# Edge pass of a graph transformer layer: the biases of three projections move from a product of their own into the weights' last row

### What does this kernel compute?

```
def _layernorm(x, axis=-1, eps=1e-05):
    m = jnp.mean(x, axis=axis, keepdims=True)
    v = jnp.var(x, axis=axis, keepdims=True)
    return (x - m) / jnp.sqrt(v + eps)
...
    x = _layernorm(x + _L1_gnn_ref(x, edge_index, edge_attr_128, ...), axis=-1)
    x = _layernorm(x + _L2_gnn_ref(x, L2_gnn_Wq, L2_gnn_bq, ..., edge_index), axis=-1)
...
    def _L2_gnn_ref(x, Wq, bq, Wk, bk, Wv, bv, Wo, bo, ..., edge_index):
        src, tgt = (edge_index[0], edge_index[1])
        Q = (x @ Wq + bq).reshape(n, HEADS, DK)
        K = (x @ Wk + bk).reshape(n, HEADS, DK)
        V = (x @ Wv + bv).reshape(n, HEADS, DK)
        scores = jnp.sum(Q[tgt] * K[src], axis=-1) / math.sqrt(DK)
        ... softmax over the edges of one target, alpha ...
        messages = alpha[:, :, None] * V[src]
        agg = jax.ops.segment_sum(messages, tgt, num_segments=n).reshape(n, HID)
        ...
```

### What was edited?

The last of the 128 transposed features is no longer copied: the copies out of PSUM write 127 rows, and the 128th row of `xsT` and `xdT` is set to one, once, before the first step. Since the features sum to zero, x[127] is minus the sum of the others, so each weight row k < 127 has row 127 subtracted from it, and row 127 itself becomes the bias. Three loads of the weights' row 127 to all partitions (`low`) and four small VectorE operations do this before the first step, and the two ring buffers are filled with ones while the weights are on their way. The bias product and its weight loads go.

```diff
--- before.py
+++ after.py
@@ -537,6 +537,7 @@
         per = 2 if cols <= 256 else G
         nv = {0: 0, 1: 2, 2: 4, 3: 8}[l]
         fill, self.filled = not self.filled, True
+        folds, TOP = l in (2,), D - 1
         Z = NT // ESTEPS
         first = lambda st: st.j * -G + (T - G) if spread else st.j * G
         n_got = 16 * G if spread else 32 * G
@@ -547,6 +548,8 @@
             if l != 3:
                 ws, wd = sb(c2, "ws", [D, cols]), sb(c2, "wd", [D, D])
                 brow = sb(c2, "brow", [128, cols if l else D])
+            if folds:
+                low, ones_set = sb(c2, "low", [128, 3 * D]), sem(pre + "ones_set")
             t1, t2 = sb(c2, "t1", [P, ER, G, D]), sb(c2, "t2", [P, ER, G, 2 * D if l == 1 else D])
             ps_s = self.ps(c2, pre + "ps_s", [128, G, 128])
             ps_d = ps_s if l == 0 else self.ps(c2, pre + "ps_d", [128, G, 128])
@@ -639,6 +642,7 @@
                 W += [(b3[:, k, :], rows_of(a["L1_gnn_b" + n], 128)) for k, n in enumerate("BCE")]
             if l == 2:
                 W += [(brow[:, k * D:k * D + D], rows_of(a["L2_gnn_b" + n], 128)) for k, n in enumerate("kvq")]
+                W += [(low[:, k * D:k * D + D], rows_of(a["L2_gnn_W" + n][TOP, :], 128)) for k, n in enumerate("kvq")]
             with ExitStack() as c3:
                 block = c3.enter_context(nc.Block())
 
@@ -767,8 +771,7 @@
                                 mm(o[:, 0:D], dst_t, wd[:], start=False, stop=False, **kw)
                                 i = mm(o[:, 0:D], eaT[:, slot, k, :], we[:], start=False, stop=True, **kw)
                             if l == 2:
-                                mm(o[:, 0:3 * D], self.e0[:], brow[:], start=True, stop=False, **kw)
-                                mm(o[:, 0:2 * D], src_t, ws[:, 0:2 * D], start=False, stop=False, **kw)
+                                mm(o[:, 0:2 * D], src_t, ws[:, 0:2 * D], start=True, stop=False, **kw)
                                 i = mm(o[:, 2 * D:3 * D], dst_t, wd[:], start=False, stop=True, **kw)
                             if l == 3:
                                 mm(o[:, 0:408], src_t, ws[:], start=True, stop=False, **kw)
@@ -794,7 +797,10 @@
                     def evac(st):
                         st.freed(act, prod, ER, per)
                         st.ready(act, tr_s)
-                        A.copy(xsT[:, st.slot(ER)], ps_s[:, :, 0:P]).then_inc(ev_s, 1)
+                        if folds and st.peeled and st.j == 0:
+                            act.wait_ge(ones_set, 1)
+                        rows = TOP if folds else 128
+                        A.copy(xsT[0:rows, st.slot(ER)], ps_s[0:rows, :, 0:P]).then_inc(ev_s, 1)
                         if l == 1:
                             st.ready(act, tr_e)
                             A.copy(eaT[:, st.slot(ER)], ps_e[:, :, 0:P]).then_inc(ev_e, 1)
@@ -840,6 +846,13 @@
                 def _(dve):
                     V, ch = nc.vector, Chain(dve, own)
 
+                    def fold(bias, to, k, n):
+
+
+                        lows = low[:, k * D:k * D + n]
+                        ch(V.scalar_tensor_tensor(out=lows, in0=bias, scalar=ident[:, TOP:D], in1=lows, op0=ALU.mult, op1=ALU.subtract))
+                        ch(V.tensor_tensor(to, to, lows, ALU.add))
+
                     def gather_columns(st):
                         if spread and st.has(XR):
                             st.sent(dve, got, n_got)
@@ -865,6 +878,9 @@
 
                     for j in range(XR):
                         gather_columns(Step(0, j, EU))
+                    if folds:
+                        ch(*[V.memset(t[:], 1.0) for t in ((xsT, lone.xT) if l == 1 else (xsT, xdT))])
+                        V.memset(t1[:, 0, 0, 0:1], 0.0).then_inc(ones_set, 1)
                     dve.wait_ge(weights, 16 * len(W))
                     if fill:
                         V.tensor_copy(blank[:], over_tiles(bo[:], Z)).then_inc(fills, 1)
@@ -880,6 +896,9 @@
                     if l == 1:
                         ch(V.tensor_tensor(b3[:, 0, :], b3[:, 0, :], b3[:, 1, :], ALU.add))
                         ch(V.tensor_tensor(brow[:, 0:D], b3[:, 0, :], b3[:, 2, :], ALU.add))
+                    if l == 2:
+                        fold(brow[:, 0:2 * D], ws[:, 0:2 * D], 0, 2 * D)
+                        fold(brow[:, 2 * D:3 * D], wd[:], 2, D)
                     if l != 1:
                         ch(V.memset(ends[:], -BIG))
                     V.memset(t2[:, 0, 0, 0:1], 0.0).then_inc(weights_done, 1)
@@ -888,7 +907,8 @@
                     def evac(st):
                         st.freed(dve, prod, ER, per)
                         st.ready(dve, tr_d)
-                        V.tensor_copy(xdT[:, st.slot(ER)], ps_d[:, :, 0:P]).then_inc(ev_d, 1)
+                        rows = TOP if folds and l == 2 else 128
+                        V.tensor_copy(xdT[0:rows, st.slot(ER)], ps_d[0:rows, :, 0:P]).then_inc(ev_d, 1)
 
                     def heads16(st):
 
```

### Where does the old version spend its time?

How to read it: one execution, slowest core, us unless ns; L and a number is a source line. 1 busy time by engine, 2 the same in 40 slices (tenths; PEclk the granted TensorE clock), 3 DMA queues, 4 the chain that set the end, 5 groups by cost and what they waited for, 6 DMA issues and landing times. The chain is left out here.

```text
span 4879.2 us, 86910 instructions
## 1 busy us (share of the span) xinstructions
PE 3712.1 (76%) x18778; PEld 2707.9 (55%) x18778; DVE 3288.6 (67%) x14129; ACT 2608.9 (53%) x7379; POOL 2454.2 (50%) x2036
## 2 busy tenths in 40 slices
PE   4777747866999866388655279999995899975997
PEld 3666546645777644266543167777773566652443
DVE  5777777765777676266665268888884555568875
ACT  4676756764888743122200057777774666661222
POOL 6888824774444277666468600000002878751655
PEclk9898979988999976699955589999997888887998
DMA  4666634545666565222111223333322555541332
GB/s 137 186 184 182 181 93 130 147 116 140 198 190 190 164 177 159 66 72 69 41 25 30 60 72 90 89 88 88 87 67 64 139 153 148 149 123 50 93 90 65
DMA packets 400598, 559.68 MB, mean 115 GB/s; under 512 B 167859, under 2 KB 184457, under 8 KB 400168
## 3 DMA queue, kind: packets, MB, share of 16 engines
q1 hardware_dynamic: 237120, 439.40, 30.8%
q0 software_dynamic: 161040, 115.30, 10.4%
q10 hardware_dynamic: 2008, 0.78, 0.1%
HBM read 285.65 MB, written 283.18 MB: 117 GB/s over the span
## 5 line engine op out<-in xcount | busy, mean ns | idle before, releaser
L704 POOL DMA_INDIRECT e_xs<-x_after,e_ixs x600 | 731.4, 1219 | 1429.4 <-DVE e_ixd L480 963.9
L490 POOL DMA_INDIRECT x_after<-m_u_o,m_pcols x400 | 478.7, 1197 | 331.5 <-issue 325.3
L1896 PE MATMUL n_ps_v<-n_w,n_hid 128*125 128x128 f32 x3200 | 376.0, 276 | 34.8 <-ACT n_hid L1926 34.8
L1896 PEld LDWEIGHTS n_ps_v<-n_w,n_hid 128*125 128x125 f32 x3200 | 356.9, 188 | 59.2 <-ACT n_hid L1926 59.2
L1926 ACT ACTIVATE n_hid<-n_ps_f,n_b 128x500 f32<-128x500 f32 x400 | 271.0, 678 | 207.5 <-PE n_ps_f L1890 204.7
L490 POOL DMA_INDIRECT out_x<-m_u_o,m_pcols x200 | 239.5, 1198 | 270.5 <-issue 175.4
L1890 PE MATMUL n_ps_f<-n_hT,n_wg 128*128 128x500 f32 x800 | 352.0, 583 | 0.0
L2115 ACT ACTIVATE e_lone_o<-e_lone_o,e_lone_lnnb,e_lone_lnrs 125x128 f32<-125x128 f32 x800 | 326.5, 480 | 0.0
L797 ACT COPY e_xsT<-e_ps_s 128x500 f32<-128x500 f32 x200 | 112.6, 563 | 387.0 <-PE e_ps_s L733 358.1
L490 POOL DMA_INDIRECT agg<-m_o,m_pcols x200 | 244.0, 1220 | 133.3 <-issue 131.7
L704 POOL DMA_INDIRECT e_xs<-in_x,e_ixs x200 | 249.9, 1249 | 65.7 <-issue 59.1
(11 more groups left out here) (424 smaller groups left out, 10850.3 us busy)
## 6 DMA issues: line engine op xcount, KB each, us to landing
e_lone_x<-x_after SPq DMA_DIRECT2D x200, 224.0 KB
xd_rows<-e_xd SPq DMA_DIRECT2D x150, 224.0 KB
m_x<-xd_rows SPq DMA_DIRECT2D x150, 224.0 KB
e_lone_x<-in_x SPq DMA_DIRECT2D x100, 224.0 KB
agg<-e_blank SPq DMA_DIRECT2D x50, 448.0 KB
x_after<-e_lone_x SPq DMA_DIRECT2D x100, 224.0 KB
sums<-m_ro SPq DMA_DIRECT2D x100, 224.0 KB
y_rows<-m_u_o SPq DMA_DIRECT2D x100, 224.0 KB
```

Source lines behind the costliest of these rows:

```text
L490: self.nc.gpsimd.indirect_dma_start(dst, bass.IndirectOffsetOnAxis(cols[:, slot, k:k + 1], 0), ro[:, slot, k, :], None, bounds_check=N_NOD ...
L704: nc.gpsimd.indirect_dma_start(rows[:, slot, k, :], None, x_in, bass.IndirectOffsetOnAxis(ix[:, slot, k:k + 1], 0)).then_inc(got[slot], 16)
L1896: i = mm(ps_v[st.slot(2)][0:P, k, :], hid[:, st.slot(2), f, k, :], w2[:, f, :], start=False, stop=(k == G - 1 and f == F - 1), **kw)
```

### How long did it take before?

| | before |
|---|---|
| kernel time, median of 3 runs | 4891.99 us (4885.12 to 4903.9) |
| the profiled execution's own time | 4880.93 us |
| its span in the profile | 4879.2 us |
| mean granted TensorE clock over the span | 0.87 |
| busy over the span: TensorE, VectorE, ScalarE, GpSimd | 3712.1, 3288.6, 2608.9, 2454.2 us |

### Did it help?

New time over old: 0.9861, so faster.

The changed kernel takes 4825.86 us (median of 6 runs, 4813.4 to 4839.02), the one before 4891.4 us in the same comparison (median of 6, 4885.12 to 4913.38). The ratio is 0.9861, 95% interval 0.9834 to 0.9888: 65.5 us less by the medians, 55 to 81 us less by the interval. The profiled execution of the changed kernel has a span of 4822.8 us and a mean granted TensorE clock of 0.864.

The account below looks back on a forecast made before the run. TensorE was taken to bound layer 2's edge pass, then GpSimd at 6.1 us a step: at most 70 us back, less about 15 for the clock and under 5 for preparation, about 52 gained. Forecast 4840 us, 8 in 10 between 4808 and 4886.

Parts of the forecast that it names:

- TensorE bounds the stage before the change: Layer 2's edge pass: TensorE, busy 84.30 of 100 us at full clock, sets the 7.5 us step.
- the product is 2.6 us a step, half of the product columns: Layer 2's edge pass, TensorE: removing 384 of 768 product columns a tile saves 2.6 us a step.
- not all of it comes back: Layer 2's edge pass: GpSimd's gathers and issue need 6.1 us a step, so at most 1.4 us returns.
- the 4.9 us that the forecast gave TensorE alone: Layer 2's edge pass: the step TensorE alone would allow without the bias product, 7.5 - 2.6 us.
- the clock takes 15 us of it: Layer 2's edge pass: a less busy TensorE loses its full clock, 0.77 assumed, costing about 15 us of gain.
- the 52 forecast: Whole kernel: expected gain of about 52 us after the deductions for clock and preparation.
- TensorE's path at 6.1 us: Layer 2's edge pass: 3.8 us of work at clock 0.77 plus 1.15 us of wait, per step.
- the loads, memsets and folding cost under 5 us: Before the edge pass's first step: new loads, two memsets and four small VectorE operations cost under 5 us.
- it ends slower if the clock falls to 0.50 for the whole stage: Layer 2's edge pass: 8.8 us a step, 65 us more, 4957 us; slower by over 0.5% had chance 0.07.
- the 70 forecast as the most: Layer 2's edge pass: upper limit of the gain, 1.4 us a step over 50 steps.

### Why was the prediction right, and where a size was off?

The forecast was 4840 us with 4808 to 4886 as the range, a gain of 52 us; measured were 4825.86 us and 65.5 us. The main cause is the one that was forecast: the product of the biases was 2.6 us of each 7.5 us step on TensorE, which set the step of layer 2's edge pass, and without it the step falls until GpSimd's gathers set it, at 6.05 us. In the profiles the stage, taken from the edge pass's first weight load to the table load behind it, goes from 392.6 to 316.2 us. With the product put back alone, and all else of the change kept, it took 392.4 us, and the kernel 0.9991 of the time before (0.9965 to 1.0018).

- That TensorE bounds the stage before the change: right. With half of the gathers left out of the kernel before, its stage still took 390.2 us.
- That the product is 2.6 us a step, half of the product columns: right. In the timeline the products of successive tiles followed each other by 1.30 us before (their first weight loads at 2254.61, 2255.91, 2257.20 us) and by 0.65 us after (2207.47, 2208.12, 2208.77 us); four times the difference is 2.6 us.
- That not all of it comes back, since GpSimd needs 6.1 us a step for its four gathers and their issue, so at most 1.4 us a step: right, and this was the step that kept the forecast from about 130 us. After the change 200 gathers followed each other every 1.523 us, 6.09 us for four, with hardly any hold-up. With half of them left out of the changed kernel the step fell to 5.4 us and the stage to 287.2 us; it did not fall to the 4.9 us that the forecast gave TensorE alone, since TensorE's wait for VectorE's multiply was 1.6 us a step there (58.7 us in 37 steps) and not 1.15. With the bias product put back for one tile in four the stage grew by only 4.2 us, since TensorE then had time to spare. VectorE, busy 149.7 us in 33 steps of the changed kernel or 4.5 us a step, stayed under that too.
- That the clock takes 15 us of it, since a TensorE with less to do won't keep its full clock: the clock did fall, but the 15 us were not there, and they make most of the 24 us between the 52 forecast and the 76.3 that the stage gave. Nor did the forecast work them out: it had TensorE's path at 6.1 us as well, and two equal limits of 6.1 us add up to no loss. The clock was taken from a stretch of another stage, where TensorE was busy 66.06 us of 100 and the granted clock was 0.77. Here TensorE was busy 70.89 and 65.92 us of 100, and the clock was 0.93 and 0.95. At that clock its path, over these 200 us of 33 steps, is (136.8 + 44.2)/33 = 5.5 us a step, busy time and wait for the multiply together, under GpSimd's 6.05; so the fall of the clock cost nothing. TensorE fell behind there and caught up afterwards: at 2253.88 us it waited for gathered rows again. By the forecast's own sum the two paths would have met only at 0.77 throughout.
- That the loads, memsets and folding cost under 5 us, before the first step: right; they cost nothing that shows. The first product started 16.9 us after the first weight load before the change (2042.00 against 2025.12 us) and 17.0 us after it (2059.54 against 2042.57 us). The last preparing operation of VectorE started at 2055.51 us, 12.9 us after the first load, and the transposes of the first gathered rows only at 2056.64 us, 14.1 us after it, as before the change.
- That it ends slower if the clock falls to 0.50 for the whole stage: it didn't fall so far; of the two windows of 100 us the lower had 0.93.

The stage gave 76.3 us, 6 more than the 70 forecast as the most: the 70 counted 50 steps of the steady middle. Before, the stage was TensorE's chain: 16.9 us to the first product, 370.8 us to the start of the last tile's products, 4.9 us from there to the end. Now it is GpSimd's: 1.2 us to the first gather, 303.1 us to the start of the last one, 11.9 us to the end. The steady part gave 67.7 us; the rest is that gathers can start 15.7 us earlier than products, less a tail that is 7.0 us longer. That the medians of the kernel show 65.5 us and not 76 lies within the interval of 55 to 81 us; executions of the changed kernel alone lie between 4813.4 and 4839.02 us.

### What carries over to other kernels?

Before taking work off the engine that sets a step, add up what the next engine needs for that step, issue gaps included: here 4 x (1.21 + 0.30) us on GpSimd told that 1.4 of the 2.6 us would come back, and the profile shows "busy 80%" for an engine that has no time left. A constant that is added by a product costs as much as any other product of as many columns (here the bias product's 384 columns took 0.65 us a tile, as did the 384 of the other two together), and a known sum of the rows lets it ride in a row that is otherwise redundant. A granted clock read in another stage is no price for this one; first see whether the engine would still be on the path at that clock.

### What did the runs show of the hardware?

The clock of one stage doesn't follow from TensorE's busy share in another: 66.06 us of 100 went with 0.77 before the change, in the stage behind layer 1's edge pass; 65.92 us of 100 went with 0.95 in layer 2's edge pass after it. No run here tells what makes the difference.

The edge pass of layer 1, whose code is the same in all kernels, took 561.4 us in the profile of before (from its first weight load to that of the stage behind it) and 575.7 us in that of after; this is 14.3 of the 17.4 us by which layer 2's edge pass began later in the changed kernel's profile. Nothing ties it to the change, though six profiles are too few to rule that out: with the product put back, and with it put back for one tile in four, the same pass took 564.9 and 562.3 us; with half of the gathers left out it took 563.2 us in the kernel before and 575.0 us in the changed one. Executions of one and the same kernel differ by as much: the last of these took 4797.51 us when it was profiled and 4784.7 to 4785.62 us three more times. What goes with the longer time is TensorE's clock. A window of that pass, in the profile after and then in that with the product put back for one tile in four:

```profile
1400.00:1550.00 150.00, 140.42 (x812) 111.50 (x811) 103.61 (x409) 114.74 (x231) 60.67 (x51) 0.89 0.61 176
```

```profile
1400.00:1550.00 150.00, 139.95 (x896) 110.35 (x895) 111.14 (x441) 124.27 (x251) 65.97 (x55) 0.98 0.68 192
```

TensorE is equally busy in both, but gets 812 matmuls done at a granted clock of 0.89 and 896 at 0.98. In that window the two profiles with the longer pass had 0.89 and 0.91, the four others 0.95 to 0.98. Why the clock was lower in those two no run here shows. It means that a single profile of this kernel can be 14 us off in a stage that nobody touched, and that a change is to be read in its own stage.
